# Own task orders and a preparation stream for the first and last three steps of an attention and feed-forward kernel

**Trace summary.** One profiled execution on the slowest core, in us unless ns is written; L12 is line 12 of the kernel. 1 busy time (PEld: TensorE's weight loads), 2 busy tenths in 40 slices (PEclk: granted clock), 3 DMA queues, 4 the chain that ended last, 5 costly groups with the idle time before them and its releaser, 6 DMA issues. The chain is left out here.

```text
span 1941.3 us, 45865 instructions
## 1 busy us (share of the span) xinstructions
PE 1745.5 (90%) x18714; PEld 1062.4 (55%) x18714; DVE 1239.1 (64%) x2454; ACT 1053.7 (54%) x1954; POOL 909.5 (47%) x1038
## 2 busy tenths in 40 slices
PE   4578899999999999999999999686659999999998
PEld 1345566666676666666666666454444444444443
DVE  4544687777877868778778687675693444344442
ACT  4546668687586686875867768453252222221221
POOL 1335457476484574754846748362351222222221
PEclk9679999999999999999999999878879999999999
DMA  5301202202112022021120220512230110111100
GB/s 171 104 28 42 80 13 80 91 2 92 40 53 91 2 91 90 2 91 40 54 91 2 91 83 11 186 51 85 71 110 33 44 44 1 44 44 44 44 22 22
DMA packets 46311, 115.56 MB, mean 60 GB/s; under 512 B 5388, under 2 KB 9612, under 8 KB 45080
## 3 DMA queue, kind: packets, MB, share of 16 engines
q1 hardware_dynamic: 43800, 104.25, 15.6%
q0 software_dynamic: 2304, 8.39, 1.1%
HBM read 72.78 MB, written 31.46 MB: 54 GB/s over the span
## 5 line engine op out<-in xcount | busy, mean ns | idle before, releaser
L751 POOL TENSOR_TENSOR arena<-arena 128x512 f16<-128x512 f32 x512 | 560.0, 1117 | 215.7 <-ACT arena L907 215.4
L899 ACT ACTIVATE arena<-psum 128x512 f32<-128x512 f32 x512 | 309.3, 611 | 107.4 <-PE psum L1436 60.8
L907 ACT ACTIVATE arena<-arena 128x512 f16<-128x512 f32 x512 | 328.0, 649 | 0.8 <-PE psum L1456 0.8
L950 ACT ACTIVATE arena<-psum,arena 128x512 f32<-128x512 f32 x128 | 88.2, 689 | 360.3 <-PE psum L1473 360.3
L1289 PE MATMUL psum<-arena 128*128 128x512 f16 x672 | 262.0, 390 | 12.0 <-DVE arena L1033 5.7
L1290 PE MATMUL psum<-arena 128*128 128x512 f16 x672 | 259.4, 386 | 0.0
L1293 PE MATMUL psum<-arena 128*128 128x512 f16 x672 | 259.1, 386 | 0.0
L1483 PE MATMUL psum<-arena 128*128 128x512 f16 x1024 | 241.9, 378 | 8.0 <-DVE arena L1226 7.2
L1473 PE MATMUL psum<-arena 128*128 128x512 f16 x1024 | 243.3, 380 | 1.4 <-DVE arena L1214 1.4
L781 POOL TENSOR_TENSOR arena<-arena 128x512 f16<-128x512 f32 x64 | 73.0, 1140 | 358.8 <-DVE arena L1221 358.8
L1221 DVE CAST arena<-arena 128x512 f16<-128x512 f32 x128 | 72.1, 563 | 255.7 <-ACT arena L950 255.7
(11 more groups left out here) (120 smaller groups left out, 3330.9 us busy)
## 6 DMA issues: line engine op xcount, KB each, us to landing
arena<-in_x SPq DMA_DIRECT2D x32, 512.0 KB, 4.5
arena<-x_scratch SPq DMA_DIRECT2D x32, 512.0 KB, 5.3
arena<-in_L_ffn_W SPq DMA_DIRECT2D x16, 1024.0 KB, 5.2
arena<-arena SPq DMA_DIRECT2D x16, 512.0 KB, 6.6
x_scratch<-arena POOLq DMA_DIRECT2D x16, 512.0 KB, 6.2
x_scratch<-arena SPq DMA_DIRECT2D x16, 512.0 KB, 3.0
out<-arena SPq DMA_DIRECT2D x16, 512.0 KB, 3.5
arena<-in_ctx SPq DMA_DIRECT2D x16, 384.0 KB, 5.3
```

The lines of the kernel that those rows point to most:

```text
L751: gp.tensor_tensor(pl[l][:, h % NP, :], pf[l][:, h % NF, :], ph[l][:, h % NP, :], ALU.subtract).then_inc(p_lo[l].sem, 1)
L899: sc.activation(pf[l][:, h % NF, :], bank(u.bank), ACT.Exp, scale=SCALE / (QS * QS) if l == 0 else SCALE).then_inc(read[u.bank], 1)
L907: sc.activation(ph[l][:, h % NP, :], pf[l][:, h % NF, :], ACT.Copy).then_inc(p_hi[l].sem, 1)
```

**Starting point.**

| what | before |
|---|---|
| median of three runs (lowest to highest) | 1943.0 us (1940.11 to 1943.58) |
| the profiled execution: its own time, its span | 1943.18 us, 1941.3 us |
| mean granted clock | 0.957 |
| TensorE matmul busy (share of the span) | 1745.5 us (90%) |
| VectorE busy | 1239.1 us (64%) |
| ScalarE busy | 1053.7 us (54%) |
| GpSimd busy | 909.5 us (47%) |

**Reference program.**

```python
# x: (16, 256, 512), ctx_768: (16, 256, 384), 16 heads of 32, f32
x = x + L0_xattn(layernorm(x), ctx)  # Q = l2norm(x Wq + bq), K = l2norm(ctx Wk + bk), softmax attention,
                                     # then layernorm(out Wo + bo + (x Wq + bq)) * gamma + beta
x = x + L0_ffn(layernorm(x))         # Hadamard, rows rounded to 4 bits, times a ternary 512x512 weight
x = x + L1_xattn(layernorm(x), ctx)  # plain cross attention, scores clipped, softmax, Wo
x = x + L1_ffn(layernorm(x))         # gelu(x ternary(W1).T + b1) ternary(W2).T + b2, FF = 2048
# ternary(W): scale = mean(|W|) over the whole matrix, then round(W / scale) cut to -1, 0, 1
```

**Change tried.** Steps 0, 1, 2, B, B + 1 and B + 2 get orders of their own in `ORDERS`; the other steps keep `ORDER`. Weight preparation becomes a fifth stream of tasks (digit 4 in the strings), with PSUM banks from the common pool in place of fixed ones, planned for each step. The signs of W1 and W2 and their turning move from step B + 2 to step B + 1. Ahead of step 0, the context is the first load, the weight order begins with K, GpSimd's wait for all constants goes to the two places that use them, and the rows of the q and k biases get a semaphore of their own. The staging of the ternary weight of the small feed-forward moves to buffers of attention 1, and the fetch of step 1 no longer waits for it.

```diff
+ORDERS = {
+    0: ("000400000000000440000000000000404000000000000000"),
+    1: ("0111111110111040001001101001001011010101010000110111010111011404141414441000100100110000111001011111"
+         "01111111404"),
+    2: ("2011111121101210011001210012101112000010100101020001011011101012102211020121211200220020000221221111"
+         "222220222212220121102012012121021212112101221"),
+    B: ("2311331331123133112114321112111121112334331132332143312123131141312132313433113133333333332114323431"
+         "1121132212232111123323421322232242233221211232221221122112121"),
+    B + 1: ("2343333233433232343333233424323333432333424323324334343332344342233234433234333333222232242442223434432"
+         "2222222222224242222"),
+    B + 2: ("33333333333333333333333333333433333434333334334333334343443"),
+}
...
-LAST_POOLS = {"all": tuple(range(2, 8))}
+PREPARE = {
+    0: [("weight", 0), ("weight", 1), ("bias_split", 0), ("weight", 2), ("weight", 3)],
+    1: [("tern_signs", 0), ("tern_sum", 0)] + [("tern_turn", c) for c in range(DC)] + [("weight", n) for n in range(4, 8)],
+    B: [("mean", n) for n in range(2 * WC)] + [("mean_done", 0)],
+    B + 1: [("mean_sum", 0)] + [x for n in range(2 * WC) for x in (("signs", n), ("turn_signs", n, 0), ("turn_signs", n, 1))],
+    B + 2: [("stats_b", k) for k in range(BT)] + [("rstd_b", 0)] + [("norm_b", k) for k in range(BT)],
+}
...
+def task_order(i):
+    active = [0 <= i - n < B for n in range(len(ALL))]
+    streams = [stream if x else [] for stream, x in zip(STREAMS, active)] + [PREPARE.get(i, [])]
+    order = ORDERS[i] if i in ORDERS else [n for n in ORDER if active[int(n)]]
+    return [(PART[task], task) for task in merged(streams, order)]
...
-    bank_of = BANK_OF if len(active) > 1 or "1b" not in active else LAST_BANK_OF
-    for name in pe_fills(active):
+    bank_of = banks_of(tasks, POOLS)
+    for name in [name for task in tasks for name, _ in fills(task)]:
...
-        W = [(l, m) for l in range(2) for m in "qkvo"]
+        W = [(l, m) for l in range(2) for m in "kqvo"]
...
-        stage_t = back0.rearrange("p (c n) -> p c n", c=DC)
+        stage_t = ph_raw[1].rearrange("p (c n) -> p c n", c=DC)
...
-        tern0_at = (0, {("values_ready", 0): 0})
-        split_more_at = (1, {("head", 0, 1 + 2 * n): 4 + n for n in range(4)})
-        mean_at = (B, {("head", 0, 1 + 2 * n): n for n in range(2 * WC)})
...
-        thresholds_at = (B + 2, {("head", 1, 0): 0})
-        signs_at = (B + 2, {("head", 1, 1 + 2 * n): n for n in range(2 * WC)})
...
-        turn_signs_at = (B + 2, {("head", 1, 2 * n + 5): n for n in range(2 * WC)})
...
+            sp.dma_start(CT, batch(cd, 0)).then_inc(ctx_loaded.sem, 16)
             sp.dma_start(xn0, batch(xd, 0)).then_inc(x_loaded.sem, 16)
             load_w(0)
             load_w(1)
-            sp.dma_start(CT, batch(cd, 0)).then_inc(ctx_loaded.sem, 16)
+            for n in row_names[:2]:
+                sp.dma_start(rows[n], t[n].rearrange("(a n) -> a n", a=1).broadcast_to([P, D])).then_inc(rows_loaded, 16)
...
                     elif kind == "fetch":
-                        if i == 1:
-                            sp.wait_ge(bias_lo, len(bias_names))
-                            sp.wait_ge(setup_dve, DC + 2)
                         fetch(l, b)
...
             pool.wait_ge(const_ready, CONSTS)
-            pool.wait_ge(consts_loaded, 16 * (len(row_names) + 1))
...
                     elif kind == "beta":
+                        if b == 0:
+                            pool.wait_ge(consts_loaded, 16 * (len(row_names) - 1))
...
-                    elif kind == "scores":
-                        if i == 1 and l + k == 0:
-                            pe.wait_ge(setup_act, DC + 1)
...
+                    elif kind == "turn_signs":
+                        turn_signs(l, at[0], use["sg", l, at[0]])
```

More of the change, by code:

```diff
@@ L222, with kept_apart @@
 PART = {task: part for stream, part in zip(STREAMS, ALL) for task in stream}
+PART.update({task: "w" for stream in PREPARE.values() for task in stream})
 TASKS = merged(STREAMS, ORDER)
[L226 to L246, removed]
+def task_order(i):
[3 more added lines that the diff above has]
+    return [(PART[task], task) for task in merged(streams, order)]
+def kept_apart(tasks):
+    at = {task: n for n, task in enumerate(tasks)}
+    pairs = [[at[task] for task in x] for x in APART if all(task in at for task in x)]
+    late = ("normalise", 1) in at and ("round", 0, 0) in at and at["normalise", 1] > at["round", 0, 0]
+    return all(b < c or d < a for a, b, c, d in pairs) and not late
+assert all(kept_apart([task for _, task in task_order(i)]) for i in range(B + len(ALL) - 1))
 class Use:
@@ L254, in __init__, with plan @@
         self.bank, self.filled_at, self.free_at, self.read_at = bank, filled_at, free_at, read_at
-def plan(active, base):
+def plan(tasks, base):
     count = [[0] * 8, [0] * 8]
-    uses = {("before", n): Use(n, base[0][n], base[1][n], base[1][n]) for n in range(8)}
-    bank_of = BANK_OF if len(active) > 1 or "1b" not in active else LAST_BANK_OF
-    for name in pe_fills(active):
+    uses = {}
+    bank_of = banks_of(tasks, POOLS)
+    for name in [name for task in tasks for name, _ in fills(task)]:
         n = bank_of[name]
@@ L276, in steps @@
 def steps(emit):
-    base = [[0] * 8] * 2
+    base, kept = [[0] * 8] * 2, {}
     for i in range(B + len(ALL) - 1):
-        active = [part for n, part in enumerate(ALL) if 0 <= i - n < B]
-        uses, counts = plan(active, base)
-        emit(active, i, i % 2, uses)
+        tasks = task_order(i)
+        uses, counts = plan([task for _, task in tasks], base)
+        kept.update({name: use for name, use in uses.items() if name[0] in ("tw", "tt")})
+        emit(tasks, i, i % 2, {**kept, **uses})
         base = plus(base, counts)
+    return base[1]
 def xattn_ffn(nc, t):
@@ L428, in xattn_ffn @@
         consts_loaded = sem("consts_loaded")
+        rows_loaded = sem("rows_loaded")
         w_loaded = [sem(f"w_loaded{n}") for n in range(2)]
@@ L512, in batch_of @@
         def batch_of(i, part):
-            return i - ALL.index(part)
+            return i - ALL.index(part) if part in ALL else None
         def halves(l, odd, part):
@@ L534, in xattn_ffn @@
         block = ctx.enter_context(nc.Block())
-        W = [(l, m) for l in range(2) for m in "qkvo"]
+        W = [(l, m) for l in range(2) for m in "kqvo"]
         stage_w = [a.rearrange("p (c n) -> p c n", c=DC) for a in qk_raw[1]]
-        stage_t = back0.rearrange("p (c n) -> p c n", c=DC)
+        stage_t = ph_raw[1].rearrange("p (c n) -> p c n", c=DC)
         stage_b = [X1[:, 0, :], X1[:, 1, :], xn1[:, 0, :]]
-        gt0, tr0 = (a.rearrange("p t n -> p (t n)").bitcast(F16).rearrange("p (c n) -> p c n", c=DC) for a in (xn1, out1))
+        gt0, tr0 = (pf[1][:, n * NT:(n + 1) * NT, :].rearrange("p t n -> p (t n)").bitcast(F16).rearrange("p (c n) -> p c n", c=DC)
+                    for n in range(2))
         wb = [qk_raw[0][0], qk0]
@@ L543, in xattn_ffn, with split_by @@
         wb_signs = [qk_raw[0][1][:, n * DC * D // 2:(n + 1) * DC * D // 2].bitcast(F16) for n in range(2)]
-        def beside(i, task, *plans):
-            return [plan[task] if i == step and task in plan else None for step, plan in plans]
-        split_at = (0, {("stats", 0): 0, ("normalise", 0): 1, ("split_ctx", 0, NT - 1): 2, ("split_x", 0, NT - 1): 3})
-        tern0_at = (0, {("values_ready", 0): 0})
-        split_more_at = (1, {("head", 0, 1 + 2 * n): 4 + n for n in range(4)})
-        mean_at = (B, {("head", 0, 1 + 2 * n): n for n in range(2 * WC)})
-        mean_done_at = (B, {("head", 0, 2 * (2 * WC)): 0})
-        mean_first_at = (B + 2, {("fetch", 1): 0})
-        thresholds_at = (B + 2, {("head", 1, 0): 0})
-        signs_at = (B + 2, {("head", 1, 1 + 2 * n): n for n in range(2 * WC)})
-        stats_b_at = (B + 2, {("head", 1, 2 + 2 * k): k for k in range(BT)})
-        rstd_b_at = (B + 2, {("head", 1, 2 * BT + 1): 0})
-        norm_b_at = (B + 2, {("head", 1, 2 * BT + 2 + 2 * k): k for k in range(BT)})
-        turn_signs_at = (B + 2, {("head", 1, 2 * n + 5): n for n in range(2 * WC)})
+        def split_by(l, m):
+            return W.index((l, m)) + 1
         @block.sync
@@ L595, in _ @@
                     sp.dma_start(stage_b[n // 2][row:row + 1, :], t[name].rearrange("(a n) -> a n", a=1)).then_inc(bias_loaded, 16)
-            for n in row_names:
+            for n in row_names[2:]:
                 sp.dma_start(rows[n], t[n].rearrange("(a n) -> a n", a=1).broadcast_to([P, D])).then_inc(consts_loaded, 16)
@@ L628, in load_front, with step @@
                     sp.dma_start(tiles(cT_raw[1]), batch(ctxd, b)).then_inc(ctx_fetched.sem, 16)
-            def step(active, i, odd, use):
+            def step(tasks, i, odd, use):
                 if i == B:
@@ L633, in step @@
                     load_wb(0)
-                for part, (kind, l, *at) in task_order(active):
```

(169 more changed lines are left out.)

26 lines of the change are left out of this document (11 added, 15 removed).

**Predicted.** TensorE was taken as the limit over most of the span, waiting for other engines in the two ramps, with VectorE limiting step B + 2. 18 + 28 - 10 + 9 = 45 us, so 1943 becomes 1898 us, range 1868 to 1922 us.

**Outcome.** Change in run time: -4.3%.

The kernel takes 1858.63 us (1858.05 to 1858.76, four runs) against 1943.29 us (1940.11 to 1943.96) for the kernel before: a ratio of 0.957, 95% interval 0.9558 to 0.9581.

What follows compares the result with a forecast made beforehand.

Steps and rivals of the forecast that it cites:

- 18 us for the front: Front ramp: about 10 us of TensorE's two early waits plus nearly all 8.7 us of turning the small ternary weight.
- two early waits (context, normalised rows): Front: TensorE waits 11.2 us for the context, up to 8.2 us for normalised rows; about 10 of 19.4 us gained.
- the wait for the small ternary weight: Front: turning this weight costs TensorE another 8.7 us, counted as gained nearly whole.
- 28 us from step B + 2 by moving the signs: Step B + 2, limited by VectorE: without the signs' 36.4 us it should shrink by about 28 us.
- 10 us of growth in step B + 1 for the moved signs: Step B + 1: the signs' 36.4 us nearly fill VectorE, TensorE and ScalarE get turning and copies; 10 us growth.
- 9 us from TensorE's other waits in the last steps: Last steps: their own orders should save some 9 us of TensorE's other waits; the least certain term.
- The other side: Step B + 1 grows 36.4 us, B + 2 returns 25.1, front nothing: about 1954 us; slower by over 0.2%: 0.06.

**Why the prediction was right about the direction and wrong about the size.**

**The main cause.** The largest part of the gain hangs on where the weight preparation stands in the queues of the engines. With the new interleaving of the attention work kept, and only the preparation put back beside its old tasks (the signs still in step B + 1), the kernel took 1906.4 us instead of 1858.6 us: 47.8 us more, of a gain of 84.7 us. The other parts, each undone alone, cost less: the signs put back into step B + 2 19.4 us, the old loads and GpSimd's wait for all constants 11.2 us, the old order in step 2 6.9 us. These numbers are not shares of the gain, and that they add up to 85.3 us is in part luck: in step B the new interleaving with the old places took 101.0 us, where the old interleaving with the old places took 93.4 us, so 7.6 of the 47.8 us are a loss that the kernel before did not have.

**The mechanism**, read from step B of the kernel before. The timeline of VectorE (start, length, operation, idle time before and its releaser):

```profile
1234.15 2.28 DVE L1001 TENSOR_REDUCE arena<-arena 128x1 f32<-128x2048 f32 x1
1248.26 2.29 DVE L1001 TENSOR_REDUCE arena<-arena 128x1 f32<-128x2048 f32 x1 [11.83 <-DMA arena<-in_L_ffn_W]
1250.46 1.28 DVE L1097 SCALAR_TENSOR_TENSOR arena<-psum,arena 128x512 f16<-128x512 f32 x2
```

that of ScalarE, that of TensorE, and that of SyncE, which issues the loads:

```profile
1238.76 0.60 ACT L887 ACTIVATE arena<-psum 128x512 f16<-128x512 f32 x1 [0.27 <-PE psum L1303]
```

```profile
1251.80 1.47 PE L1421 MATMUL psum<-arena 32*128 32x256 f16 x24 [10.74 <-DVE arena L1097]
```

```profile
1235.83 0.97 SPq L610 DMA_DIRECT2D arena<-arena  x1
1242.81 0.39 SPq L582 DMA_DIRECT2D arena<-in_L_ffn_W  x1
```

VectorE's split of the keys (L1097, which writes the second f16 part) had its input from ScalarE at 1239.4 us, but stood behind the second of the means of |W1| and |W2|, taken chunk by chunk, which waited until 1248.3 us for its chunk of W1; the split could start only at 1250.5 us, and TensorE idled 10.7 us for scores that had nothing to do with the weights. Nor do these scores use the keys: by the kernel's plan of the banks they (heads 8 to 11 of attention 0) go into the PSUM bank out of which that split reads. The chunk's load was issued at 1242.8 us; by the code it waits until q has been copied out of its buffer, a copy issued at 1235.8 us. After the change the second mean stands where its chunk has landed:

```profile
1206.06 2.27 DVE L996 TENSOR_REDUCE arena<-arena 128x1 f32<-128x2048 f32 x1
```

It starts without waiting for a load; none of the waits listed for VectorE in step B is for one, and the 10.7 us are gone. With the banks planned anew and the preparation at its old places TensorE waits 9.9 us there again, so the new banks alone do not remove the wait. The Trainium skill, in "PSUM — Partial Sum Buffer", section "Engine vs sequencer instructions", says that the queues of ScalarE, VectorE and GpSimd are strictly first in, first out; the three rows of VectorE's timeline above agree.

The front shows the like. VectorE's waits for ScalarE's half of a weight split, from the start to the second store of a turned context, first before and then after:

```profile
DVE arena L971 <- ACT arena L801: 23.3, 4, 9.3
```

```profile
DVE arena L966 <- ACT arena L800: 8.4, 3, 6.0
```

With only the preparation put back beside its old tasks these waits came to 22.6 us again (6.2 us up to the first of these stores and 16.4 us from there to the second). Before, the splits of the biases and of Wv stood in VectorE's queue between the turned context and the turned x, so that the projection of q waited behind weights that it did not need; TensorE lost 2.2 us there.

**The term that failed: 18 us for the front.** The prediction took about 10 us of two early waits (context, normalised rows) and 8.7 us of the wait for the small ternary weight. The first size was right: the old loads and wait put back alone delay the first x2 store, which ends step 3, by 11.9 us. The second was right too: with the preparation at its old places TensorE waits 8.8 us there again. But the front gave 43.8 us. What failed is that the orders of steps 0 to 2 were put at nothing beyond those 8.7 us: with the old orders put back alone, preparation included, the first x2 store came 32.5 us later. Of these 32.5 us, 17.0 us hang on the places of the preparation, which held up VectorE and ScalarE and not only TensorE, and 7.7 us on the interleaving of step 2, which has no preparation; the remaining 7.8 us were not taken apart. The prediction added waits of TensorE named by their direct releasers, and never asked what the releaser itself had stood behind. With the earlier loads and the old orders of steps 0 to 2 the first store of a turned context stayed at 25.2 us, against 25.7 us before the change and 16.2 us after it. The gain was undersized by 39.7 us; about 26 us of that are the front's, the rest is in the terms of the last steps.

**28 us from step B + 2 by moving the signs: right.** The step went from 72.9 to 43.2 us, 29.7 us less. With the signs put back there, the own orders of the steps ahead kept, it took 76.1 us.

**10 us of growth in step B + 1 for the moved signs: too much.** It grew by 4.0 us, from 67.0 to 71.0 us, with some 3 us of VectorE's other work now behind its end. VectorE was idle there for 33.9 of 67.0 us and is now idle for 9.6 us, while TensorE idles 19.8 us, as before (19.4 us): the signs fill gaps. This too is the work of their places: with the new interleaving and the signs at the old heads the same step took 83.9 us, and with the old order as well 90.0 us, where moving the signs saved at most 7 us in all.

**9 us from TensorE's other waits in the last steps: too little.** Step B alone gave 15.0 us, of which the 10.7 us behind the mean are the largest piece.

**The other side**, in which step B + 1 grows by all of the signs' 36.4 us and the front gains nothing, did not come. With the old orders of the last three steps step B + 1 grew by 23.0 us, VectorE being busy 68.6 of its 90.0 us; with its own order and places it grew by 4.0 us. The front kept part of its gain in every run.

**The clock was left out of the sum.** For the same matmuls in the front (1373 and 1372) TensorE was busy 151.6 us before and 139.3 us after, so 12.3 of the 43.8 us are matmuls that took less time, and 31.6 us are idle time. The granted clock of the four stretches went from 1.00, 0.77, 0.82, 0.93 to 1.00, 0.83, 0.83, 0.99. The Trainium skill's page "TensorE: Matmul & The Clock Gate", Part 1, has 1.2 GHz as the default and 2.4 GHz as what activity releases; the second to fourth stretches agree, since the clock rose where TensorE's idle share fell (from 39, 27 and 16% to 35, 21 and 6%). The 1.00 of the first stretch cannot be taken at its word: in the kernel before, the row gives 1.00 from 26 to 38 us too, where a matmul of 128x512 took 0.63 us, and 0.38 us from 38.3 us on. Here, closing gaps in the front brought more than the gaps.

**What to carry to other kernels.**

Where an engine works off its queue in order, as the rows of step B show of VectorE, one-off preparation hung beside a convenient task can stop that engine for a load or for another engine, and everything behind it waits, though the wait shows up elsewhere under an innocent name. For each long wait of the bounding engine, look at the releaser's own timeline: if it had its inputs long before it ran, find what stood ahead of it in the queue, and move that to where its inputs have landed and nothing urgent follows. Moving work from a full step to an idle one saves little by itself (at most 7 us here) unless it is also spread over the gaps of the step that receives it, which took 90 us in the old order and 71 us in its own.

**What the runs showed of the hardware.**

VectorE's first sign operation (128x2048, f32 to f16, one input) took between 1276 and 2176 ns in the same form; its shortest, median and longest times in step B + 2 before and in step B + 1 after:

```profile
L1014 DVE TENSOR_SCALAR arena<-arena x8: 1287/2110/2176, 1398.5 to 1446.2; 128x2048 f16<-128x2048 f32 x8
```

```profile
L1010 DVE TENSOR_SCALAR arena<-arena x8: 1276/1278/1797, 1273.8 to 1331.0; 128x2048 f16<-128x2048 f32 x8
```

The two timelines say which are the long ones. Of these 16 operations, the nine that started while GpSimd was in a subtraction of 128x512 took 1.51 to 2.18 us, and the seven others 1.28 to 1.29 us. Of the 16 second sign operations (two inputs), the five that started in such a subtraction took 3.06 us each, the eleven others 2.35 us. In step B + 2 before, seven of the eight first and three of the eight second operations met such a subtraction; in step B + 1 after, two and two did. That is why the signs cost 31.4 us instead of 36.4 us. GpSimd pays as well: its subtractions took up to 3133 ns in step B + 1 after, in the midst of the signs, and 1089 to 1096 ns in step B + 2 after, where there are none. So in these traces VectorE's sign operations beside GpSimd's subtractions cost both engines time. The Trainium skill, "SBUF — State Buffer", section "Who interferes with whom", says that the two share a pair of ports, which for VectorE operations such as tensor_scalar in a two-port mode the one that comes first holds for its whole instruction while the other waits; the times of the first sign operation agree with it, but no run here shows that a port is the cause.
